# Bias products on 128 rows, a rank product moved within its step, a residual split in three, and rich sums placed between other work

**Profiler page.** The page is one execution under the profiler, slowest core; times in us unless marked ns, Lnnn a source line. Parts: engine busy times, 40 slices in busy tenths (PEclk is TensorE's granted clock), DMA queues, the critical chain, the costliest instruction groups (busy, mean ns, idle before and its releaser), DMA issues.

```text
span 587.4 us, 18983 instructions
## 1 busy us (share of the span) xinstructions
PE 526.6 (90%) x5253; PEld 397.7 (68%) x5284; DVE 531.2 (90%) x2150; ACT 479.0 (82%) x1986; POOL 265.4 (45%) x320
## 2 busy tenths in 40 slices
PE   0499999999999999999999999999999999999940
PEld 0276777777777777777777777777777777777730
DVE  4447999999999999999999999999999999999972
ACT  0479888989888889898888898988888989888731
POOL 3022344554444445544444455444444554444542
PEclk9999999999999999999999999999999999999975
DMA  2011112111111211111111111111112111110110
GB/s 85 9 46 46 29 39 55 55 39 40 40 45 54 54 54 53 36 43 38 44 54 54 54 54 36 43 37 45 54 54 54 54 36 45 36 44 28 29 37 21
DMA packets 36350, 25.97 MB, mean 44 GB/s; under 512 B 2649, under 2 KB 36322, under 8 KB 36322
## 3 DMA queue, kind: packets, MB, share of 16 engines
q1 hardware_dynamic: 36322, 25.64, 15.0%
HBM read 21.43 MB, written 4.19 MB: 44 GB/s over the span
## 4 chain that ended last, share of the span: by engine, by line
PE 50%; ACT 32%; issue 10%; POOL 3%; DVE 2%; ACTq 1%; DMA 1%; SPq 0%; POOLq 0%; DVEq 0%
PE pre L455 15%; ACT squares L568 12%; PE pre L445 8%; PE tab_ps L359 6%; PE rich_ps L416 5%; ACT signs L608 4%; PE pre L463 3%; ACT mask_t L511 3%; ACT squares L622 3%; ACT upd L638 3%; PE turn_ps L492 2%; PE turn_ps L490 2%; ACT rank_r L521 2%; PE turn_ps L346 1%; ACT sel_t L553 1%
## 5 line engine op out<-in xcount | busy, mean ns | idle before, releaser
L655 POOL TENSOR_TENSOR rstd<-var,minus_half 128x4 f32<-128x4 f32 (+1 forms) x128 | 127.7, 997 | 261.0 <-ACT var L572 239.5
L455 PEld LDWEIGHTS pre<-tab,onehot 128*128 128x128 bf16 x2880 | 172.8, 98 | 27.1 <-issue 0.6
L455 PE MATMUL pre<-tab,onehot 128*128 128x128 bf16 x2880 | 182.9, 220 | 0.0
L568 ACT ACTIVATE squares<-pre 128x128 bf16<-128x128 f32 x480 | 127.2, 286 | 32.1 <-PE pre L455 28.3
L844 DVE SCALAR_TENSOR_TENSOR pre<-pre,rstd,g1o 128x128 f32<-128x128 f32 x480 | 136.2, 350 | 1.9 <-issue 1.9
L568 ACT ACTIVATION_READ_ACCUMULATOR squares<-pre 128x1 f32 x480 | 103.9, 217 | 0.0
L868 DVE SCALAR_TENSOR_TENSOR agg<-msg,wgt,agg 128x128 f32<-128x128 f32 x320 | 91.4, 343 | 0.0
L445 PE MATMUL pre<-tab,ident 128*128 128x512 bf16 x288 | 79.4, 385 | 1.3 <-ACT msg L578 1.3
L578 ACT ACTIVATE msg<-pre 128x512 f32<-128x512 f32 (+1 forms) x128 | 73.5, 574 | 0.0
L828 DVE TENSOR_SCALAR onehot<-rank_t 128x512 bf16<-128x512 bf16 x192 | 61.2, 360 | 0.0
L463 PE MATMUL pre<-bias_rows,ones 3*128 3x512 bf16 (+1 forms) x128 | 47.5, 371 | 0.4 <-DVE pre L844 0.4
(11 more groups left out here) (163 smaller groups left out, 1084.8 us busy)
## 6 DMA issues: line engine op xcount, KB each, us to landing
adj_sb<-in_adj SPq DMA_DIRECT2D x32, 256.0 KB, 2.7
xt_sb<-in_xt SPq DMA_DIRECT2D x32, 128.0 KB, 2.1
xt_late<-in_xt SPq DMA_DIRECT2D x32, 128.0 KB, 2.1
x_sb<-in_x SPq DMA_DIRECT2D x32, 128.0 KB, 2.1
out<-y SPq DMA_DIRECT2D x32, 128.0 KB, 1.9
w<-in_L_gnn_W SPq DMA_DIRECT2D x2, 128.0 KB
g1b<-in_L_gnn_g SPq DMA_DIRECT2D x1, 64.0 KB
g2b<-in_L_gnn_g SPq DMA_DIRECT2D x1, 64.0 KB
```

The lines of the kernel that those rows point to most:

```text
L455: last = pe.matmul(pre[T.bank][:, q, :], pick, tab[:, G.par, part, jb, 0:O], start=False, stop=(jb == NH - 1 and part == 2), skip_group_ch ...
L568: last = nc.scalar.activation(squares[:, T.buf, q, :], pre[T.bank][:, q, :], ACT.Square, accum_out=ssq[:, T.buf, q:q + 1])
L655: pool.tensor_tensor(rstd[:, T.buf, 0:kn], var1[:, T.buf, 0:kn], minus_half[:, 0:kn], ALU.pow).then_inc(rstd_done, 1)
```

**Starting point.**

| what | before |
|---|---|
| time, median of 3 | 589.34 us |
| time of the profiled execution | 589.14 us |
| its span | 587.4 us |
| PE busy, whole span | 526.6 us (90%) |
| DVE busy, whole span | 531.2 us (90%) |
| ACT busy, whole span | 479.0 us (82%) |
| POOL busy, whole span | 265.4 us (45%) |
| from 200 to 340 us: PE, DVE, ACT, POOL busy of 140 us | 135.26, 136.90, 123.68, 67.29 us |
| start of the first rank product (L346) of two graphs that follow each other | 293.78 and 310.55 us |
| GpSimd's residual (L670, L672, L675), mean of one | 800, 855, 727 ns |
| granted TensorE clock from 200 to 340 us | 1.00 |

**Reference program.**

```python
m_j = einsum('bnd,do->bno', x, W1[:D]);  m_i = einsum('bnd,do->bno', x, W1[D:])
pre = m_j[:, None, :, :] + m_i[:, :, None, :] + b1
msg = gelu(layernorm(pre, g1, be1))                  # 32 x 256 x 256 x 128
agg = einsum('bijo,bij->bio', msg, adj)
updated = layernorm(concat([x, agg]) @ W2 + b2, g2, be2)
out = layernorm_without_gain(x + updated)
```

**Modification.**

- The three bias rows stand on 128 partitions instead of 3 (rows past the third are multiplied by zeros), and so the bias products have 128 rows.
- In round 3 TensorE makes the degrees and the rank rows ahead of the rank product; ScalarE copies the rank after the order codes.
- GpSimd's residual is three operations in the rounds 3, 0 and 1, each behind a wait for VectorE's last sums of the round before (`accs_before`); before, all three stood in round 3.
- VectorE takes the three weights of the rich rows in turn with the three sums of the rich step before; the sums of that step stood at the end of the round, after the one-hots.
- The output's moments, norm and store are moved by up to one graph; the load of x comes one graph later, and the last graphs take one more pass.

```diff
-        bias = sb("bias", [PARTS, 3, O])
-        bias_rows = sb("bias_rows", [PARTS, 3, O], bf16)
+        bias = sb("bias", [P, 3, O])
+        bias_rows = sb("bias_rows", [P, 3, O], bf16)
...
-            pe.matmul(pre[T.bank][:, 0:T.kn, :], ones[0:PARTS, :], bias_rows[:, 2, :].unsqueeze(1).to_broadcast([PARTS, T.kn, O]),
+            pe.matmul(pre[T.bank][:, 0:T.kn, :], ones[:, :], bias_rows[:, 2, :].unsqueeze(1).to_broadcast([P, T.kn, O]),
                       start=False, stop=True, skip_group_check=True).then_inc(shift_done, 1)
...
         def update_norm(G):
             act.wait_ge(rstd2_done, G.n)
-            wait(act, y_steps, 3 * (G.n - 1))
+            wait(act, y_steps, 3 * (G.n - 1) - 2)
...
-        def residual(G):
+        def residual(G, part, at=0):
+            wait(pool, acc_done, at)
+            if part == 0:
+                pool.wait_ge(updn_done, G.n)
+                wait(pool, out_written[G.par], 16 * (G.m - 1))
+                ins = pool.tensor_tensor(y[:, G.par], upd[:, :, :], wide(g2o), ALU.mult)
+            elif part == 1:
+                pool.wait_ge(y_steps, 3 * G.n - 2)
+                ins = pool.tensor_tensor(y[:, G.par], y[:, G.par], wide(be2b), ALU.add)
+            else:
+                pool.wait_ge(y_steps, 3 * G.n - 1)
+                pool.wait_ge(x_in[G.par], 16 * G.m)
+                ins = pool.tensor_tensor(y[:, G.par], y[:, G.par], x_sb[:, G.par], ALU.add)
+            ins.then_inc(y_steps, 1)
...
 # pe_graph
                 if i == 3 and there(g, c + 2):
-                    rank_product(graph(g, c + 2), 2 * g + c - 1)
                     degrees(graph(g, c + 2))
                     rank_rows(graph(g, c + 2))
+                    rank_product(graph(g, c + 2), 2 * g + c - 1)
...
 # act_graph
-                if i == 3 and there(g, c + 2):
-                    copy_rank(graph(g, c + 2), S * (2 * g + c) + S - 1)
                 if i == 3 and there(g, c + 1):
                     copy_sel(graph(g, c + 1))
                 if i == 3 and there(g, c + 2):
                     order_codes(graph(g, c + 2))
+                    copy_rank(graph(g, c + 2), S * (2 * g + c) + S - 1)
+
+        def accs_before(g, c, i):
+            if not there(g, c, i - 5):
+                return B * KTOT
+            T = step(g, c, i - 5)[1]
+            return T.a + T.kn
...
 # pool_graph
+                if i == 0 and there(g, c - 3):
+                    residual(graph(g, c - 3), 1, accs_before(g, c, i))
+                if i == 1 and there(g, c - 3):
+                    residual(graph(g, c - 3), 2, accs_before(g, c, i))
                 if i == 2 and there(g, c - 2):
                     rstd_update(graph(g, c - 2))
-                if i == 2 and there(g, c - 3):
+                if i == 3 and there(g, c - 2):
+                    residual(graph(g, c - 2), 0, accs_before(g, c, i))
+                if i == 3 and there(g, c - 3):
                     rstd_out(graph(g, c - 3))
-                if i == 3 and there(g, c - 2):
-                    residual(graph(g, c - 2))
...
+        def rich_part(g, c):
+            for q in range(RICH_SLOTS):
+                if there(g, c):
+                    rich_weight(graph(g, c), q, KTOT * (2 * g + c - 1))
+                if there(g, c - 1):
+                    G, T = step(g, c, -1)
+                    acc_slot(G, T, q, G.n - 1)
...
 # dve_graph
-                if i == 3 and there(g, c):
-                    rich_weights(graph(g, c), KTOT * (2 * g + c - 1))
-                if i == 3 and there(g, c - 3):
-                    out_norm(graph(g, c - 3))
+                if i == 3:
+                    rich_part(g, c)
```

More of the change, by code:

```diff
@@ L105, in gnn_kernel @@
         w2c = sb("w2c", [P, 2, O])
-        bias = sb("bias", [PARTS, 3, O])
-        bias_sum = sb("bias_sum", [PARTS, 2])
-        bias_part = sb("bias_part", [PARTS, PARTS, 3, O], bf16)
-        bias_rows = sb("bias_rows", [PARTS, 3, O], bf16)
+        bias = sb("bias", [P, 3, O])
+        bias_sum = sb("bias_sum", [P, 2])
+        bias_part = sb("bias_part", [P, PARTS, 3, O], bf16)
+        bias_rows = sb("bias_rows", [P, 3, O], bf16)
         g1b = sb("g1b", [P, O])
@@ L354, in table_product @@
             wait(nc.tensor, code_done, codes)
-            nc.tensor.matmul(tab_ps[:, :, O:2 * O], ones[0:PARTS, :], bias_rows[:, 0, :].unsqueeze(1).to_broadcast([PARTS, NH, O]),
+            nc.tensor.matmul(tab_ps[:, :, O:2 * O], ones[:, :], bias_rows[:, 0, :].unsqueeze(1).to_broadcast([P, NH, O]),
                              start=True, stop=False, skip_group_check=True)
@@ L497, in update_product @@
             nc.tensor.wait_ge(late_in[G.par], 16 * G.m)
-            nc.tensor.matmul(end_ps[:, 1, :, :], ones[0:PARTS, :], bias_rows[:, 1, :].unsqueeze(1).to_broadcast([PARTS, NH, O]),
+            nc.tensor.matmul(end_ps[:, 1, :, :], ones[:, :], bias_rows[:, 1, :].unsqueeze(1).to_broadcast([P, NH, O]),
                              start=True, stop=False, skip_group_check=True)
@@ L805, in select_rich, with rich_weight @@
             last.then_inc(sel_done, 1)
-        def rich_weights(G, a_free):
+        def rich_weight(G, q, a_free):
             dve = nc.vector
[L810 to L816, removed]
+            if q == 0:
+                dve.wait_ge(adjr_done, G.n)
+                dve.wait_ge(rankr_done, G.n)
+                wait(dve, acc_done, a_free)
+            ins = dve.scalar_tensor_tensor(chosen[:, G.par, q, :], rich_ps[:, 1, :], own_rank[:, q:q + 1], adj_r[:, :],
+                                           ALU.is_equal, ALU.mult, accum_out=wgt_r[:, G.par, q:q + 1])
+            if q == RICH_SLOTS - 1:
+                ins.then_inc(wgtr_done, 1)
         def make_onehot(G, T):
@@ L921, in sp_graph @@
                 load_xt_late(graph(g, c - 1))
-                load_x(graph(g, c - 1))
+            if there(g, c - 2):
+                load_x(graph(g, c - 2))
             if there(g, c + 2):
@@ L925, in sp_graph @@
                 load_adj(graph(g, c + 2))
-            if there(g, c - 3):
-                store_y(graph(g, c - 3))
+            if there(g, c - 4):
+                store_y(graph(g, c - 4))
         def pe_graph(g, c):
@@ L981, in act_graph @@
                     update_square(graph(g, c - 2))
-                if i == 1 and there(g, c - 3):
+                if i == 2 and there(g, c - 3):
                     out_var(graph(g, c - 3))
@@ L1026, in dve_graph @@
                     find_rich(graph(g, c + 1))
-                if i == 0 and there(g, c - 3):
-                    out_moments(graph(g, c - 3))
+                if i == 0 and there(g, c - 4):
+                    out_norm(graph(g, c - 4))
                 if i == 1 and there(g, c + 1):
@@ L1047, in dve_graph @@
                         make_onehot(*step(g, c, i + ahead))
-                if there(g, c, i - 4):
+                if i < 3 and there(g, c, i - 4):
                     G, T = step(g, c, i - 4)
                     for q in range(T.kn):
-                        acc_slot(G, T, q, G.n - 1 if T.levels is None else G.n - 2)
+                        acc_slot(G, T, q, G.n - 2)
                 if i == 1 and there(g, c + 1):
                     number_rich(graph(g, c + 1))
+                if i == 1 and there(g, c - 3):
+                    out_moments(graph(g, c - 3))
         def fast_pass(eng, one_graph):
@@ L1061, in fast_pass @@
                 one_graph(g, 1)
-            for c in range(5):
+            for c in range(6):
                 one_graph(B // 2 - 1, c)
@@ L1138, in gen_pool @@
             rstd_update(G)
-            residual(G)
+            for part in range(3):
+                residual(G, part)
             rstd_out(G)
@@ L1188, in _ @@
             for dst, src in ((w1[:, :, :], W1.rearrange("(a p) o -> p a o", p=P)), (w2[:, :, :], W2.rearrange("(a p) o -> p a o", p=P)),
-                             (bias[:, 0, :], b1.partition_broadcast(PARTS)), (bias[:, 1, :], b2.partition_broadcast(PARTS)),
-                             (bias[:, 2, :], be1.partition_broadcast(PARTS)), (g1b[:, :], g1.partition_broadcast(P)),
+                             (bias[:, 0, :], b1.partition_broadcast(P)), (bias[:, 1, :], b2.partition_broadcast(P)),
+                             (bias[:, 2, :], be1.partition_broadcast(P)), (g1b[:, :], g1.partition_broadcast(P)),
                              (g2b[:, :], g2.partition_broadcast(P)), (be2b[:, :], be2.partition_broadcast(P))):
@@ L1267, in _ @@
             dve.scalar_tensor_tensor(w2c[:, :, :], w2sum[:, :].unsqueeze(2).to_broadcast([P, 2, O]), -1.0 / O, w2[:, :, :], ALU.mult, ALU.add)
-            dve.scalar_tensor_tensor(bias[:, 0:2, :], bias_sum[:, :].unsqueeze(2).to_broadcast([PARTS, 2, O]), -1.0 / O, bias[:, 0:2, :],
+            dve.scalar_tensor_tensor(bias[:, 0:2, :], bias_sum[:, :].unsqueeze(2).to_broadcast([P, 2, O]), -1.0 / O, bias[:, 0:2, :],
                                      ALU.mult, ALU.add).then_inc(consts_dve, 1)
@@ L1276, in _ @@
```

(4 more changed lines are left out.)

**Effect.** The kernel now needs 5.3% less time.

| what | before | after |
|---|---|---|
| time, median | 589.17 us (4 runs, 588.84 to 589.36) | 557.88 us (4 runs, 557.71 to 558.01) |
| ratio | | 0.9469, 95% interval 0.9453 to 0.9486 |
| span of the profiled execution | 587.4 us | 555.9 us |
| one graph in the middle of the run | 16.78 us | 15.76 us |
| TensorE, VectorE, ScalarE, GpSimd busy from 200 to 340 us | 135.26, 136.90, 123.68, 67.29 us | 134.13, 134.60, 130.84, 70.12 us |

The change took 31.3 us off. The time of one graph is the distance between the rank products of graphs that follow each other, over ten graphs: 209.9 to 377.7 us before, 201.4 to 359.0 us after. The 31 distances from the first rank product to the last add up to 508.7 us before and 476.1 us after, 32.6 us less. Ahead of the first, 4.6 us were lost, and behind the last 3.5 us were won (58.7 against 55.2). The three make the 31.5 us that the spans differ by.

What follows compares the result with a forecast made beforehand. VectorE and TensorE were taken to bound together; cut to 15.4 to 15.8 and about 15.8 us, with mutual waits about 16.1 a graph, 0.7 less, 21 us over about 30 graphs; ends cost up to 1 us: 568 us, 557 to 580.

Steps and rivals of the forecast that it cites:

- two engines bound a graph together: Middle of the run: VectorE, busy 136.9 of 140 us, and TensorE, busy 135.3, together set the 16.77 us a graph.
- A bias product of 3 rows: On TensorE: changing the number of rows costs 0.07 to 0.1 us; six a graph give 0.4 to 0.6 us.
- The rank product's wait for the update's norm: On TensorE: degrees and rank rows placed ahead fill this wait, saving 0.5 us a graph.
- TensorE's two terms: On TensorE: the filled rank product wait, 0.5 us a graph, and the six bias products, 0.4 to 0.6 us.
- about 15.8 us: The time a graph TensorE would need once the rank product's wait and the bias products' extra cost go.
- VectorE's relief of 1.0 us a graph: Rich sums no longer slowed by GpSimd's residual: 0.54 us from two, 0.46 from another, leaving VectorE 15.4 to 15.8 us.
- The engines also wait for each other: Allowance for waits between engines, given as the reason for expecting about 16.1 us a graph.
- The ends: Start and end of the run: wider bias loads and the added pass at the end cost up to 1 us.
- The way to a slower kernel: GpSimd's waits for VectorE's sums delay its inverse roots and idle VectorE; 0.3 us a graph gives 599 us; slower 0.06.

**Why the prediction was right and where it was off.**

The direction was right, and the time of 557.88 us lay at the very lower edge of the range. The gain was 31.3 us where 21 were forecast, and that the number came so near is in part luck: the bound on VectorE was wrong, and on TensorE one term was too small and one too large by about as much.

The main cause of the measured gain is that the bias products have as many rows as the products around them. With that change alone the kernel took 570.99 us, 18.1 us less than before. The later place of the rank product brought it to 560.24 us, 10.7 us more, and the rest of the change (GpSimd's residual in three parts, the rich sums, the moved norms, loads and stores) to 557.88. The other way round, with the bias products alone put back on 3 rows the new kernel took 580.23 us, 22.4 us more.

The time of a graph is set by a loop of two engines. In the kernel before it looks like this:

```profile
293.78 0.27 PE L346 MATMUL turn_ps<-mask_t,upto_edge 128*128 128x256 bf16 x1 [0.53 <-ACT upd L638]
...
302.92 0.28 ACT L568 ACTIVATE squares<-pre 128x128 bf16<-128x128 f32 x1 [0.76 <-PE pre L455]
...
310.55 0.27 PE L346 MATMUL turn_ps<-mask_t,upto_edge 128*128 128x256 bf16 x1 [0.53 <-ACT upd L638]
```

TensorE works from its first products of a graph's last round to those that ScalarE squares, 9.14 us. ScalarE then works until TensorE may begin the same products for the next graph, 7.63 us. Together that is the 16.77 us which one graph took.

- The prediction said that two engines bound a graph together, VectorE being one: this step failed. VectorE's 136.9 of 140 us were no bound. With VectorE's and GpSimd's part of the change alone the kernel took 591.71 us, 2.6 more than before, though VectorE was then busy only 121.08 of 140 us. With that part left out and the other two in, it took 560.24 us, and VectorE was busy for 137.92 of 140 us at 15.75 us a graph. An instruction that a port holds up counts as busy, and how long it is held depends on what meets what. The chain of waits in the profile before had it right: it ran over TensorE for 50% of the span, over ScalarE for 32% and over VectorE for 2%.
- A bias product of 3 rows was priced at 0.07 to 0.1 us, read from what follows it; six gave 0.4 to 0.6 us. This term was too small. Such a product costs 0.1 us behind and 0.1 us ahead, and the second was overlooked, because the time ahead of a product is not in the product's own line. (The price behind came out low too, for the three products behind were taken at 0.25 us each, where their starts are 0.22 apart.) But only the three products in TensorE's part of the loop count: that part fell by 0.70 us (9.14 to 8.44), 0.1 ahead and 0.1 behind each and 0.1 more where f32 products follow. A graph became 0.74 us shorter by the bias products alone.
- The rank product's wait for the update's norm, 0.5 us a graph, was said to be filled by other products. This term was too large. The wait became one for a copy that ScalarE makes just ahead of that norm, 0.64 us long, and the new order was worth 0.28 us a graph. With this part alone put back the kernel took 566.81 us, 8.9 more than with it. Of the 0.54 us by which TensorE may now begin earlier, 0.10 went to the update's norm, which the rank product still meets, and 0.15 to a stand of 0.3 us at every second graph.
- So TensorE's two terms, forecast at 0.5 us each, measured 0.74 and 0.28. Their sum came out, and with it the "about 15.8 us" for TensorE (15.76 measured), by luck.
- VectorE's relief of 1.0 us a graph had about the right size and half of the places. The rich step's first sum fell from 744 to 284 ns, as forecast (0.46 us). The two later rich sums, from which 0.54 us were forecast, gave 0.06 (614 to 584 ns), since GpSimd's first operation now meets one of them. In their place the one-hots, from which nothing was forecast, fell from 371 to 283 ns, 0.53 us a graph. GpSimd's second and third operations run beside the norms of VectorE, which read and write PSUM, at no cost to these (351 ns before, 347 after). All this was worth nothing per graph, since the other two parts alone also give 15.75 us.
- "The engines also wait for each other", at 0.3 us a graph, was an allowance that nothing in the rows asked for. It turned TensorE's 15.8 us into the 16.1 that were forecast, and so made the sum too small.
- The ends were said to cost up to 1 us. The first rank product comes 4.6 us later (VectorE's first instruction at 12.16 us instead of 8.41, behind the wider bias loads), and 3.5 us came back behind the last one, so 1.1 us are lost. Without VectorE's part of the change nothing comes back at the end (59.1 us from the last rank product, 58.7 before); which of its moves shortens the end was not tried.
- The way to a slower kernel, GpSimd's new waits starving VectorE, did not come: the idle time ahead of VectorE's norms is 0.0 us over ten graphs.

The Trainium skill's page "SBUF — State Buffer", under Who interferes with whom, says that VectorE and GpSimd share a pair of ports, that a VectorE instruction with at most one SBUF input outside the 2-port modes does not contend with GpSimd, and that beside one in a 2-port mode whoever issues first has the pair for the whole instruction and blocks the other. The traces fit both: the norms, with one tile in PSUM, stayed at 347 ns beside GpSimd's additions, while a sum with one tile, from SBUF to SBUF, took 744 ns beside them and 284 ns away from them. In which mode that sum ran no run here shows.

**What to carry to other kernels.**

Where a stream of products of 128 rows has a few smaller ones between them, try to fill these up with zeros to 128 rows (here 0.2 us for each, against a few us once for the wider loads), and look for their price on both sides of them, in the distances of the starts. Take the bound from the loop of waits that repeats, measured from one handover to the next, and not from an engine's busy share: a share of 98% can hold a microsecond of being held up that goes elsewhere once the others move. Work of a waiting engine that stands ahead of a wait is free, and the same work moved behind it is paid in full: ScalarE's variance, 0.19 us, made a graph longer by just that.

**What the runs showed of the hardware that was not expected.**

- A product of 64 rows between products of 128 costs the same 0.2 us as one of 3 rows (16.59 and 16.58 us a graph with such bias products), and hardly any of it is in the product's own line: its mean is 380 ns with 128 rows and was 385 with 3.
- With the rank product last in its round, TensorE stands 0.3 us at every second graph, with no wait that the profile shows (distances of 15.61 and 15.92 us). With the rank product first the graphs are even (16.04 us), and so they are in the kernel before. The cause is open.
- Three small bias vectors copied to 128 partitions instead of 3 (64 KB each instead of 1.5 KB) put off VectorE's first work by 2.9 to 3.75 us: it begins at 8.40 or 8.41 us in the three kernels with 3 partitions and at 11.28 to 12.16 us in the five with 128. They stand ahead of the other weights in one queue; in the kernel after, the last of these lands 7.9 us after its issue.
